# A graph layer with a routed feed-forward on one core: how beta is added to the tiles of x

## The chip, the cores and the metric

One Trainium2 chip, one of its cores. The metric is the device time of one execution in microseconds (us). A core has TensorE (PE; its weight loads are shown apart as PEld), VectorE (DVE), ScalarE (ACT), GpSimd (POOL) and SyncE (SP), which run side by side and wait for one another by semaphores, and DMA engines that move data between HBM and the core's memory (SBUF) when an engine issues a transfer.

## The reference, cut to what matters

```python
def reference(x, src, dst, ...):
    edge_index = jnp.stack([src, dst])                     # 20000 edges, 1250 nodes, 512 features
    x = x + gnn(layernorm(x), edge_index, ...)
    x = x + ffn(layernorm(x)[None], ...)[0]                # 64 experts, top 2, capacity 512 each
    return x

def gnn(h, edge_index, W_self, b_self, W_neigh, b_neigh, ln_gamma, ln_beta):
    msg = h[dst] @ W_neigh.T + b_neigh
    neigh = segment_sum(msg, src) / maximum(degree, 1)
    x = h + relu(h @ W_self.T + b_self + neigh)
    return (x - mean(x)) * rsqrt(var(x) + 1e-5) * ln_gamma + ln_beta
```

So the output of the first layer is x + normalised * gamma + beta: beta, a row of 512 numbers, is added to every node. The feed-forward uses one pair of weights for all experts; the experts decide only the gates and which tokens are dropped for capacity.

## The kernel before, in words

The 1250 nodes lie in ten tiles of 125 rows; all ten tiles of x stay in SBUF (x_all, loaded as 128 rows each, 125 used). Products are made in fp16 by parts (a high and a low half of each factor), so one product of a tile with a 512x512 weight is 13 matmuls of 512 columns: four chunks by three pairs of halves, and a bias.

The first stage (about 17 to 92 us) has two jobs that are woven into each other. For each tile t, TensorE makes the messages G(t) (L583 to L588, into p_G), turns h of tile t+1 (turn_h, L559), and makes the self part S(t) (the same lines, into p_S). In between it counts edges: the adjacency matrix of counts is built from one-hot rows. VectorE compares keys of a window of edges with a row of places (one_hots, L920): a pair of comparisons (hot_row, hot_col) for each of 55 duos, in a ring of six slots. A quad, two duos, is multiplied by TensorE in eight matmuls (count, L607) into a PSUM bank; ACT copies the quad to one of four staging slots (stage_counts, L433), SP writes it to DRAM (L297) and, when a tile's counts are all written, reads them back as rows of the adjacency (L303). How many quads stand ahead of and behind S(t) is written out by hand in two lists, BEFORE and AFTER; SP issues in the order of the quads and waits at L302 for the writing of all that a tile's read needs. TensorE's G(t) waits for the low half of the last message (g_lo, message_low), for S(t) ACT must have copied out the last one (s_done); count(m) waits for the one-hots of its duos and for the bank.

VectorE has in this stage, for each tile: the low halves (message_low, turned_low_h, L832), the statistics of x three tiles ahead (stats_x, L835, L836), and the one-hots of the next tile. In tiles 4 to 6 it splits further weights as well. A slot of the ring comes free with the count of the duo six earlier.

POOL makes, after some constants and one indirect gather of the edge windows (L352), a loop over the tiles (L367 to L371): three small operations for tile t+3 (ve, rstd and shift, L335 to L339), which ACT needs for h of tile t+3 (norm_x, L425); then it waits until h of tile t is made, so that nobody needs the old x any more, and adds beta, held as 128 equal rows (bet), to the tile of x in place (L371). All ten additions count up the semaphore xb_done. VectorE waits for all of them at L988, once, behind its last sums of counts and ahead of the degrees; after that come the ten neighbour sums (from 92 us, L708 and L709), the residuals, the two normalisations, the routing and the feed-forward. There x_all with beta is read at L1082 (gnn_out).

Rows 125 to 127 of a tile are loaded but never used.

Of the kernel before, what the change touches and what calls it, by code (L numbers as in the profile page):

```python
# [8 lines left out]
TILES = N_NODES // ROWS  # L9
# [44 lines left out]
def gnn_ffn(nc, x, windows, dst_samples, src, dst, w_neigh_t, w_self_t, biases, gamma, beta,  # L54
            router_t, w1_t, b1, w2_t, counts, out):
    f32, f16, i32, u32 = mybir.dt.float32, mybir.dt.float16, mybir.dt.int32, mybir.dt.uint32
    ALU, ACT, AX = mybir.AluOpType, mybir.ActivationFunctionType, mybir.AxisListType
# [7 lines left out]
    with ExitStack() as ctx:  # L65
        def sb(name, shape, dt=f32):
            return ctx.enter_context(nc.sbuf_tensor(name, shape, dt))
# [4 lines left out]
        def sem(name):  # L72
            return ctx.enter_context(nc.semaphore(name))

        x_all_rows = sb("x_all", [LOADED, TILES, DIM])
        x_all = x_all_rows[0:ROWS, :, :]
# [24 lines left out]
        bet_rows = sb("bet", [LOADED, DIM])  # L102
        gam, bet = gam_rows[0:ROWS, :], bet_rows[0:ROWS, :]
# [128 lines left out]
        var_done, rstd_done, shift_done, h_done, xb_done = sem("var_done"), sem("rstd_done"), sem("shift_done"), sem("h_done"), sem("xb_done")  # L232
# [82 lines left out]
        def _(pool):  # L315
# [17 lines left out]
            def inv_std(var_sem, rstd_sem, mean_var, v_e, r, t):  # L333
                pool.wait_ge(var_sem, t + 1)
                chain(pool.tensor_scalar(v_e[:, t % 2, :], mean_var[:, t % 2, 1:2], LN_EPS, None, ALU.add))  # L335
                pool.tensor_tensor(r[:, t % 2, :], v_e[:, t % 2, :], minus_half[:, 0:1], ALU.pow).then_inc(rstd_sem, 1)
                if t >= 2:
                    pool.wait_ge(rstd_sem, t + 1)
                    pool.tensor_scalar(shift[:, t % 2, :], mean_var[:, t % 2, 0:1], r[:, t % 2, :], -1.0,  # L339
                                       ALU.mult, ALU.mult).then_inc(shift_done, 1)  # L340
# [26 lines left out]
            for t in range(TILES):  # L367
                if t + 3 < TILES:
                    inv_std(var_done, rstd_done, mv, ve, rstd, t + 3)
                pool.wait_ge(h_done, t + 1)  # L370
                pool.tensor_tensor(x_all[:, t, :], x_all[:, t, :], bet[:, :], ALU.add).then_inc(xb_done, 1)  # L371

            def inv_std_of_squares(sq_sem, rstd_sem, squares, v_e, r, i):
                pool.wait_ge(sq_sem, i + 1)
# [444 lines left out]
        def _(dve):  # L819
# [165 lines left out]

            dve.wait_ge(s_done, TILES)
            dve.wait_ge(const_done, 10)
            dve.wait_ge(xb_done, TILES)  # L988

            def general_counts():  # L990

# [303 lines left out]
```

## Time and profile before

| what | value |
|---|---|
| median of 3 runs | 190.13 us (189.78 to 191.09) |
| the profiled execution | 190.38 us, its span 188.5 us |
| PE busy | 172.8 us, 92% |
| VectorE (DVE) busy | 154.5 us, 82% |
| ACT busy | 88.1 us, 47% |
| POOL busy | 53.4 us, 28% |

The span runs from the first to the last instruction; the execution's time has 1.9 us more around it. Busy times are shares of a span with several stages, and each stage has its own bound, so they don't tell by themselves which engine a stage waits for. Matmuls overlap one another, so that their durations add up to more than the time they take: the step from one start to the next tells what one costs. In the page's slices a digit is the busy share in tenths (9 is 90% or more); PEclk is the granted TensorE clock in tenths of full speed. In timelines a name in brackets at the end says how long the engine stood idle ahead of the instruction, and who ended that.

### The profile page before, as it was taken

The page shows a single profiled execution, that of the slowest core. Times are in us where ns is not written, and L with a number is a line of the kernel's source. Part 1 is how long each engine was busy: PE and PEld are TensorE (multiplying, and loading weights), DVE is VectorE, ACT ScalarE, POOL GpSimd, SP SyncE. Part 2 cuts the span into 40 slices and gives each one's busy share as a digit, 9 for nine tenths or more (in the row PEclk, how much of TensorE's full clock was granted, in tenths as well). Part 3 has the DMA queues.
Part 4 walks back from the last instruction along what each step waited for, and adds up shares of the span by engine and source line. Part 5 has one row for each costly group of instructions (what it writes and reads, how often), then busy time and mean ns, then how long its engine had stood idle before and what let it go on. Part 6 is the DMA issues. An engine that isn't in the chain of part 4 may idle for free.

```text
span 188.5 us, 3418 instructions
## 1 busy us (share of the span) xinstructions
PE 172.8 (92%) x1184; PEld 121.6 (65%) x1184; DVE 154.5 (82%) x420; ACT 88.1 (47%) x176; POOL 53.4 (28%) x99
## 2 busy tenths in 40 slices
PE   5999999999998995899989998999999999989960
PEld 3656567767676773477666665967777776766830
DVE  4688999999999999989406785894888689988882
ACT  3654375655454563143201342474385168477710
POOL 5581445055071429300001421112121121250000
PEclk9999999999999999799999999999999999999998
DMA  5944983545553363543320000000010110103033
GB/s 153 358 154 171 361 275 59 115 63 135 109 126 51 108 119 55 122 117 68 69 68 0 3 0 2 0 0 3 0 54 0 58 56 2 58 0 109 3 109 109
DMA packets 21564, 16.13 MB, mean 86 GB/s; under 512 B 15383, under 2 KB 16145, under 8 KB 21546
## 3 DMA queue, kind: packets, MB, share of 16 engines
q1 hardware_dynamic: 21342, 15.66, 31.3%
q8 instruction: 10, 0.16, 0.4%
q0 software_dynamic: 96, 0.23, 0.3%
q14 instruction: 8, 0.07, 0.1%
q10 hardware_dynamic: 108, 0.01, 0.0%
HBM read 10.02 MB, written 5.86 MB: 84 GB/s over the span
## 4 chain that ended last, share of the span: by engine, by line
DVE 45%; PE 29%; issue 6%; ACT 6%; DMA 6%; POOL 4%; SPq 1%; DVEq 1%; ACTq 0%
DVE hot_col L920 10%; DVE hot_row L920 10%; PE p_A L547 5%; POOL rstd L376 3%; DVE stats L835 3%; DVE wn_raw L832 3%; DMA wn_raw<-in_w_neigh_t 3%; PE p_S L708 2%; PE p_S L709 2%; DVE g_lo L832 2%; ACT wn_hi L477 2%; DVE x_all L1082 2%; DMA counts<-count_stage 2%; PE p_R L547 2%; DMA adj<-counts 2%
## 5 line engine op out<-in xcount | busy, mean ns | idle before, releaser
L920 DVE TENSOR_TENSOR hot_col<-places,key_col 128x504 f16<-128x504 f16 x55 | 26.7, 486 | 0.0
L920 DVE TENSOR_TENSOR hot_row<-places,key_col 128x480 f16<-128x480 f16 x55 | 26.0, 473 | 0.8 <-PE p_A L607 0.8
L375 POOL TENSOR_SCALAR ve<-squares 125x1 f32<-125x1 f32 x20 | 5.2, 259 | 73.5 <-ACT wn_hi L477 55.2
L607 PEld LDWEIGHTS p_A<-hot_col,hot_row 128*120 128x120 f16 x220 | 15.3, 133 | 6.9 <-DVE hot_col L920 3.2
L708 PE MATMUL p_G<-g_hi,adj 125*125 125x512 f16 x50 | 19.1, 381 | 0.6 <-DMA adj<-counts 0.6
L607 PE MATMUL p_A<-hot_col,hot_row 128*120 128x125 f16 x220 | 16.3, 219 | 3.4 <-DVE hot_col L920 3.0
L708 PE MATMUL p_S<-g_hi,adj 125*125 125x512 f16 x50 | 19.0, 380 | 0.0
L709 PE MATMUL p_S<-g_lo,adj 125*125 125x512 f16 x50 | 19.0, 379 | 0.0
L709 PE MATMUL p_G<-g_lo,adj 125*125 125x512 f16 x50 | 18.9, 379 | 0.0
L477 ACT ACTIVATE wn_hi<-wn_raw,neg_mean 125x512 f32<-125x512 f32 x10 | 7.2, 720 | 23.5 <-DVE neg_mean L829 23.5
L433 ACT ACTIVATE count_stage<-p_A 120x500 f16<-120x500 f32 (+1 forms) x28 | 14.9, 576 | 2.3 <-PE p_A L607 2.3
L449 ACT ACTIVATE s_all<-p_S 125x512 f32<-125x512 f32 x10 | 6.0, 597 | 20.2 <-PE p_S L588 19.3
L335 POOL TENSOR_SCALAR ve<-mv 125x1 f32<-125x1 f32 x10 | 5.0, 496 | 36.0 <-DVE mv L836 36.0
L583 PE MATMUL p_G<-wn_hi,hT 128*125 128x512 f16 x36 | 14.4, 399 | 0.5 <-DVE g_lo L832 0.5
L584 PE MATMUL p_G<-wn_lo,hT 128*125 128x512 f16 x36 | 14.4, 399 | 0.0
L371 POOL TENSOR_TENSOR x_all<-x_all,bet 125x512 f32<-125x512 f32 x10 | 14.1, 1418 | 0.0
L583 PE MATMUL p_S<-ws_hi,hT 128*125 128x512 f16 x36 | 13.6, 379 | 0.0
L584 PE MATMUL p_S<-ws_lo,hT 128*125 128x512 f16 x36 | 13.6, 378 | 0.0
L439 ACT ACTIVATE g_hi<-p_G 125x512 f16<-125x512 f32 x10 | 5.9, 595 | 16.3 <-PE p_G L588 14.7
L477 ACT ACTIVATE ws_hi<-x_all,neg_mean 125x512 f32<-125x512 f32 x10 | 7.2, 720 | 11.3 <-DVE neg_mean L829 11.3
L1082 DVE SCALAR_TENSOR_TENSOR x_all<-ws_raw,rstd,x_all 125x512 f32<-125x512 f32 x10 | 7.5, 751 | 6.0 <-POOL rstd L376 6.0
L376 POOL TENSOR_TENSOR rstd<-ve,minus_half 125x1 f32<-125x1 f32 x20 | 11.7, 583 | 1.7
(178 smaller groups left out, 433.8 us busy)
## 6 DMA issues: line engine op xcount, KB each, us to landing
counts<-count_stage SPq DMA_DIRECT2D x27, 117.2 KB, 4.0
adj<-counts SPq DMA_DIRECT2D x10, 312.5 KB, 3.6
x_all<-in_x SPq DMA_DIRECT2D x10, 256.0 KB, 7.0
result<-s_all SPq DMA_DIRECT2D x10, 224.0 KB
wn_raw<-in_w_neigh_t SPq DMA_DIRECT2D x4, 256.0 KB, 4.6
ws_raw<-in_w_self_t SPq DMA_DIRECT2D x4, 256.0 KB, 5.7
w_raw<-in_w_t SPq DMA_DIRECT2D x2, 512.0 KB, 7.8
result<-s_all SPq DMA_DIRECT2D x10, 26.0 KB
```

The source lines that it names most:

```text
L371: pool.tensor_tensor(x_all[:, t, :], x_all[:, t, :], bet[:, :], ALU.add).then_inc(xb_done, 1)
L376: pool.tensor_tensor(r[:, i % 2, :], v_e[:, i % 2, :], minus_half[:, 0:1], ALU.pow).then_inc(rstd_sem, 1)
L433: act.activation(count_stage[:, m % STAGE_SLOTS, 0:cols], p_A[m % 2][0:HOT_ROWS, 0:cols], ACT.Copy)\
L477: act.activation(square[:, i % 2, :], of, ACT.Square, bias=neg_mean[:, i % 2, :], accum_out=to[:, i % 2, :]).then_inc(done, 1)
L547: ins = pe.matmul(bank_ap, a(k), b(k), start=(k == 0 and m == 0), stop=(k == n_chunks - 1 and m == len(pairs_) - 1 and bias_pair is None))
L583: pe.matmul(to, hT_hi[:, t % 2, k, :], w_hi[:, k, :], start=(k == 0), stop=False)
L584: pe.matmul(to, hT_hi[:, t % 2, k, :], w_lo[:, k, :], start=False, stop=False)
L607: ins = pe.matmul(p_A[m % 2][0:HOT_ROWS, PART * (g % 4):PART * (g % 4 + 1)], hot_row[:, duo % HOT_SLOTS, at, :], hot_col[:, duo % HOT_SLOT ...
L708: pe.matmul(p_N[i % 2][0:ROWS, :], adj[:, b, src_tile], g_hi[:, b, :], start=(b == 0), stop=False)
L709: ins = pe.matmul(p_N[i % 2][0:ROWS, :], adj[:, b, src_tile], g_lo[:, b, :], start=False, stop=(b == TILES - 1))
L920: ins = dve.tensor_tensor(hot[:, q, :, :].rearrange("p c (r t) -> p c r t", t=2), places[:, 0:n].rearrange("p (r t) -> p r t", t=2).unsque ...
L1082: dve.scalar_tensor_tensor(out=x_all[:, i, :], in0=centred[:, u, :], scalar=rstd1[:, u, :], in1=x_all[:, i, :], op0=ALU.mult, op1=ALU.add, ...
```

## The change

POOL no longer adds beta itself. In the same place of its loop, behind the same wait, it issues a transfer from bet to the tile of x with an add as its accumulating operation: for each of the 128 rows, 512 numbers of 4 bytes are read from bet and added to what lies in x. Each transfer counts xb_done up by 16 when it has landed, so VectorE's one wait asks for 160 in place of 10. POOL goes on to the next tile's small operations when it has issued the transfer. The transfer covers 128 rows, the addition 125.

```diff
@@ POOL, loop over the tiles
                 pool.wait_ge(h_done, t + 1)
-                pool.tensor_tensor(x_all[:, t, :], x_all[:, t, :], bet[:, :], ALU.add).then_inc(xb_done, 1)
+                pool.dma_start(x_all_rows[:, t, :], bet_rows[:, :], accum_op=ALU.add).then_inc(xb_done, 16)
@@ VectorE, ahead of the degrees
             dve.wait_ge(const_done, 10)
-            dve.wait_ge(xb_done, TILES)
+            dve.wait_ge(xb_done, 16 * TILES)
```

## Rows read from the trace of the kernel before

**Rows 1.** The page's 40 equal slices of the span: busy tenths, granted TensorE clock.
```profile
PE   5999999999998995899989998999999999989960
...
DVE  4688999999999999989406785894888689988882
...
PEclk9999999999999999799999999999999999999998
```

**Rows 2.** The page's chain that ended last: shares of the span by line.
```profile
DVE hot_col L920 10%; DVE hot_row L920 10%; PE p_A L547 5%; POOL rstd L376 3%; DVE stats L835 3%; DVE wn_raw L832 3%; DMA wn_raw<-in_w_neigh_t 3%; PE p_S L708 2%; PE p_S L709 2%; DVE g_lo L832 2%; ACT wn_hi L477 2%; DVE x_all L1082 2%; DMA counts<-count_stage 2%; PE p_R L547 2%; DMA adj<-counts 2%
```

**Rows 3.** Timeline of POOL: start, us, engine, line, operation, [idle before, releaser].
```profile
30.59 1.44 POOL L371 TENSOR_TENSOR x_all<-x_all,bet 125x512 f32<-125x512 f32 x1
...
37.32 0.28 POOL L335 TENSOR_SCALAR ve<-mv 125x1 f32<-125x1 f32 x1 [5.29 <-DVE mv L836]
...
71.56 5.62 POOL L371 TENSOR_TENSOR x_all<-x_all,bet 125x512 f32<-125x512 f32 x4
```

**Rows 4.** Timeline of VectorE (DVE): one-hot comparisons beside POOL's additions.
```profile
30.50 0.41 DVE L920 TENSOR_TENSOR hot_col<-places,key_col 128x504 f16<-128x504 f16 x1
30.83 1.47 DVE L920 TENSOR_TENSOR hot_row<-places,key_col 128x480 f16<-128x480 f16 x1
32.22 0.41 DVE L920 TENSOR_TENSOR hot_col<-places,key_col 128x504 f16<-128x504 f16 x1
...
74.58 1.47 DVE L920 TENSOR_TENSOR hot_col<-places,key_col 128x504 f16<-128x504 f16 x1
```

**Rows 5.** Timeline of TensorE (PE): where products, counts and turns of tiles start.
```profile
17.29 0.38 PE L583 MATMUL p_G<-wn_hi,hT 128*125 128x512 f16 x1
...
20.55 0.65 PE L559 MATMUL p_T<-ident,h_all 125*128 125x125 f32 x4 [0.29 <-ACT h_all L425]
...
65.38 0.38 PE L583 MATMUL p_G<-wn_hi,hT 128*125 128x512 f16 x1
...
72.33 0.62 PE L607 MATMUL p_A<-hot_col,hot_row 128*120 128x125 f16 x8
...
76.11 0.44 PE L607 MATMUL p_A<-hot_col,hot_row 128*120 128x125 f16 x4 [2.29 <-DVE hot_col L920]
...
76.72 0.43 PE L583 MATMUL p_G<-wn_hi,hT 128*125 128x512 f16 x1 [0.16 <-DVE g_lo L832]
...
81.26 1.07 PE L607 MATMUL p_A<-hot_col,hot_row 128*120 128x125 f16 x16
...
82.17 0.59 PE L559 MATMUL p_T<-ident,h_all 125*128 125x125 f32 x4
...
82.60 0.38 PE L583 MATMUL p_S<-ws_hi,hT 128*125 128x512 f16 x1
...
92.16 0.38 PE L708 MATMUL p_G<-g_hi,adj 125*125 125x512 f16 x1
```

**Rows 6.** Timelines of POOL and VectorE: the indirect gather's issue, VectorE beside it.
```profile
7.97 1.97 POOL L352 DMA_INDIRECT adj<-in_windows,start_u  x1 [1.88 <-DVE start_u L829]
...
7.55 1.28 DVE L832 SCALAR_TENSOR_TENSOR wn_lo<-wn_raw,wn_hi 128x512 f16<-128x512 f32 x2
...
13.99 1.28 DVE L832 SCALAR_TENSOR_TENSOR ws_lo<-ws_raw,ws_hi 128x512 f16<-128x512 f32 x2
```

**Rows 7.** The page's DMA issues: KB each, median us from issue to landing.
```profile
counts<-count_stage SPq DMA_DIRECT2D x27, 117.2 KB, 4.0
...
adj<-in_windows,start_u POOLq DMA_INDIRECT x1, 5.2
```

**Rows 8.** Waits of ACT and of SP's queue for counts: total us, times, longest.
```profile
ACT count_stage L433 <- PE p_A L607: 2.3, 1, 2.3
...
SPq L302 <- DMA counts<-count_stage: 15.3, 11, 2.9
```

**Rows 9.** Timeline of VectorE: its last sums of counts, then the degrees.
```profile
90.56 1.65 DVE L937 TENSOR_TENSOR sum_of_counts<-sum_of_counts,adj 125x1250 f16<-125x1250 f16 x2
...
99.19 0.19 DVE L1044 TENSOR_REDUCE deg<-p_D 125x10 f32<-125x30 f32 x1 [6.97 <-PE p_D L641]
```

## The prediction

> **What bounds the kernel now.** I read the 40 slices first [rows 1]. In the message-and-count stage, from about 20 to about 92 us (slices 5 to 20, a slice being 4.7 us), VectorE and TensorE both stand at 9 through most slices, so the slices alone can't say which of them leads. TensorE dips to 5 in slice 16 (70.7 to 75.4 us) and its granted clock to 7 in slice 17. Then the chain of work [rows 2]: the two largest lines are VectorE's one-hot comparisons at L920, a tenth of the span each. So VectorE leads in this stage, and TensorE, though nearly full, follows.
>
> Why VectorE leads is in the timelines of POOL and VectorE, held side by side. POOL adds beta in 1.44 us at 30.59 and in four instructions without a gap from 71.56, 5.62 us together [rows 3]. VectorE's comparison at 30.50 is followed by the next after 0.33 us, its normal step; that next one, at 30.83, stands beside POOL's addition and takes 1.47 us, and its successor starts after 1.39 us [rows 4]. So a POOL addition stops VectorE until it is over, at a price of 1.39 - 0.33 = 1.06 us. In that timeline such long comparisons occur eight times; the first and the last are shown [rows 4]. The other two additions met something else: the first a small comparison of the valid edges, the last a copy out of PSUM that was not longer than its kind. Eight times 1.06 is 8.5 us of VectorE in a stretch (27 to 76 us) in which it has no idle time.
>
> What that costs the end is read from TensorE's steps [rows 5]. It goes from 17.29 (first product of tile 1) to 92.16 (first neighbour product): 74.9 us. What it needs without a wait: between 65.38 and 72.33 lie two products of h, a turn and two quads of counts, 6.95 us; two quads take 81.26 to 82.17 = 0.91, a turn 82.17 to 82.60 = 0.43, so one product takes (6.95 - 0.91 - 0.43)/2 = 2.80. By the code the stretch has 18 products, 8 turns and 27.5 quads: 50.5 + 3.4 + 12.5 = 66.4 us. So 8.5 us are lost there. 
>
> **The change part by part.** Removed: ten additions, 14 us of POOL, and with them eight stops of VectorE, 8.5 us. VectorE's own work from 27 to 76.7 us is then about 49.7 - 8.5 = 41.2 us; TensorE's is 49.7 less the losses in that stretch (3.5 + about 2.5 of the small pieces), some 43.7 us. So without the stops VectorE is ahead of TensorE by about 2.5 us, and TensorE becomes the bound. This agrees with what is seen now: 8.5 - 2.5 = 6.0 us lost up to 76.7, as found, before the clock's 1.7. The one-hot ring holds six pairs, three quads, so the room isn't lost from tile to tile by more than that. As no idle time is left at 73.8 to 76.1, the dip of the clock should go too, for before 72 us the stretch is granted full speed with TensorE full. The gain at TensorE is 8.5 less the 0.5 of the first turn, and less 0.3 which I leave for L687 and for restarts: 7.7 us.
>
> Added: ten transfers issued by POOL. POOL's issuing time for them isn't shown; the nearest row is its one indirect gather of 110 rows, whose issue takes 1.97 us [rows 6] and which lands 5.2 us after issue [rows 7]. I take 1.97 for the new ones, with no less than 0 and, from its landing time, no more than 5.2 as ends. At 1.97 POOL spends 0.5 us more per tile than with the addition, and it sits idle 5.29 us ahead of the next tile's ve [rows 3]; so the three small operations behind an issue (ve, rstd, shift for tile t+4), for which ACT's h and then TensorE's turn wait, aren't moved. That cover is gone if an issue takes more than 1.44 + 5.29 = 6.7 us.
>
> Does making the descriptors stop VectorE as an addition does? No row shows it beside f16 comparisons. The nearest: the gather's issue, 7.97 to 9.94, stands beside two VectorE operations with two operands in SBUF, which start at 7.55 and take 1.28 us together; the same pair at 13.99, with POOL still, takes 1.28 as well [rows 6]. So the cost is 0.00 there. The other end is the 1.06 of an addition, or, if the whole issue is held, 1.06 + (1.97 - 1.44) = 1.6 us. I take 0, the only row of such an issue; the ends go into the rivals. Up to 2.5/8 = 0.3 us each, TensorE wouldn't notice.
>
> The Trainium skill has two rules on this, and one speaks against the change. "SBUF — State Buffer", section "Who interferes with whom", says that a VectorE operation on two SBUF operands collides with POOL's reads only, and infers that making descriptors uses the write interface; by that rule the sum is 182.7, as the gather's row has it. The same page's section "SBUF: two separate sides" says that certain VectorE modes keep POOL from writing descriptors, so that transfers wait; by it issues and landing stretch, which is the way of rival (d), and the time 182.7 as long as the gate below holds, 197 in that rival's case. The gather's 1.97 us shows no such delay.
>
> The transfers themselves: 256 KB each of x read, of beta read and of x written, on engines that carry the counts out (117.2 KB, 4.0 us to landing) and the adjacency in [rows 7]. Staging has four slots at 66.4/27.5 = 2.4 us a quad, so 9.7 us to come round; 4.0 us of landing plus at most 2.9 us in which SP stands at a wait for an earlier one [rows 8] leaves over 2 us. I cost the competition at nothing, and up to 1 us per tile at the other end.
>
> Added wait: VectorE's gate on ten landed transfers (L988). Today VectorE finishes its sums at 92.2 and idles 6.97 us for the degrees until 99.19 [rows 9]; with 7.7 us gained the degrees come at 91.5. The last transfers are issued when POOL has served tile 9 and h of tile 9 is there, about 71 us by the new pace; three earlier ones go out just ahead, so the last issue ends by about 75 and lands by 79 (5.2 - 1.97 later). 12 us of cover. Behind the gate on VectorE are the degrees and everything of the second half.
>
> After 92 us nothing changes in kind; the last count's way out and back is as long as now and starts after the last addition transfer has landed. Sum: the profiled execution is 190.38 us, a span of 188.5 and 1.9 around it, and 0.25 above the median of the runs: 190.38 - 7.7 = 182.7 us.
>
> **The rivals.** (a) Making descriptors stops VectorE in part, by half of an addition: 8 x 0.53 = 4.2 us, of which 2.5 are covered; 1.7 lost, and up to 1.7 more if a gap lowers the clock again: 184.4 to 186.1. For it: POOL and VectorE plainly exclude one another here. Against: the gather's row.
> (b) It holds VectorE for the whole issue, 1.97 us: 0.53 us more than an addition, ten times, 5.3 us, with VectorE leading as now: 195.7. It decides at a hold of 1.44 us: below that faster, above slower. For it: the additions do just this. Against: the 0.00 us beside the gather.
> (c) The transfers delay the counts: up to 1 us in a tile that VectorE no longer hides, 2 to 5 us over the stage: 184.7 to 187.7. For it: four slots only, and two quads staged at once. Against: the only wait ahead of ACT's staging now is one of 2.3 us for TensorE [rows 8].
> (d) The issues are so slow that the gate comes late: nine transfers of P us and about 9 us of small operations after 30.59, and 3 to land: 43 + 9P. It passes the degrees' 91.5 at P = 5.4, and the time of before (99.2) at 6.2; at P = 7 the gate opens at 106 and the time is 197. For it: an accumulating transfer has to read two sources. Against: it is over three times the gather.
>
> **How the numbers follow.** Forecast 0.60, (a) 0.13, (c) 0.09, (b) 0.12, (d) 0.06. About 1% (1.9 us) is what a measurement of this kernel can tell from no change. Faster by over 1%: forecast, (a) and most of (c), 0.81. Within 1%: the part of (b) with a hold of 1.2 to 1.6 us and the end of (c), 0.06. Slower: the rest of (b), and (d), 0.13. The range goes from 181.5 (the runs before reach 0.6 under the profiled one, and the restarts may cost nothing) to 187.5, which takes in (a) and nearly all of (c): about 0.8.
>
> **What would show it.** Right: all 110 comparisons at L920 near 0.40 us; VectorE idle, waiting for TensorE's counts; TensorE's way from tile 1 to the first neighbour product near 67 us; no dip of the clock near 70 us; POOL issues of about 2 us; the second half unchanged. Wrong: comparisons of 1 us and more beside POOL's issues (a, b); ACT waiting for a staging slot (c); VectorE's degrees waiting for a transfer (d). Should TensorE keep its gaps though all comparisons are short, my claim that TensorE's own steps bound the stage is wrong.

## The result, and the profile after

The changed kernel takes 194.79 us (median of 4 runs, 193.97 to 196.17), the kernel before 189.99 us beside it: a ratio of 1.0255, with an interval of 1.0203 to 1.0308. It is slower by about 5 us, where 7.7 us less were forecast. The profiled execution took 194.13 us, its span is 192.3 us. Ratios, here and below, compare undisturbed runs alone, so where runs scatter a ratio needn't be the quotient of the medians.

The first half of the forecast is there. These are the page's groups of VectorE's comparisons (number of instructions, busy us, mean ns of one, idle before):

```profile
L920 DVE TENSOR_TENSOR hot_row<-places,key_col 128x480 f16<-128x480 f16 x55 | 21.9, 398 | 1.5 <-PE p_A L607 1.4
...
L920 DVE TENSOR_TENSOR hot_col<-places,key_col 128x504 f16<-128x504 f16 x55 | 22.6, 411 | 0.0
```

The means, 398 and 411 ns, are those of an undisturbed comparison, and the longest of all 110 takes 0.42 us; none of 1.4 us is left. POOL's timeline (start, us) shows the issues of its transfers, one here and three there,

```profile
29.41 0.92 POOL L371 DMA_DIRECT2D x_all<-bet  x1
...
67.05 2.72 POOL L371 DMA_DIRECT2D x_all<-bet  x3
```

and VectorE's timeline the comparisons beside the first of them, at 29.34 and 29.67, in steps of 0.33 us:

```profile
29.34 0.41 DVE L920 TENSOR_TENSOR hot_col<-places,key_col 128x504 f16<-128x504 f16 x1
...
29.67 0.40 DVE L920 TENSOR_TENSOR hot_row<-places,key_col 128x480 f16<-128x480 f16 x1
```

In [rows 3, 4] the same place had an addition of 1.44 us and a comparison of 1.47 us. An issue costs POOL 0.92 us (three take 2.72 together) and VectorE nothing: all ten issues stand beside comparisons. TensorE's steps answer to [rows 5] (its timeline; 85.94 is the first neighbour product, 101.05 the first of the second tile's):

```profile
17.00 0.38 PE L583 MATMUL p_G<-wn_hi,hT 128*125 128x512 f16 x1
...
85.94 0.38 PE L708 MATMUL p_G<-g_hi,adj 125*125 125x512 f16 x1
...
92.16 0.43 PE L708 MATMUL p_G<-g_hi,adj 125*125 125x512 f16 x1 [2.60 <-DMA adj<-counts]
...
96.98 0.69 PE L708 MATMUL p_G<-g_hi,adj 125*125 125x512 f16 x1 [4.18 <-DMA adj<-counts]
...
98.92 2.27 PE L641 MATMUL p_D<-ones,adj 125*125 125x1 f16 x20
...
101.05 0.67 PE L708 MATMUL p_S<-g_hi,adj 125*125 125x512 f16 x1
...
104.41 0.38 PE L708 MATMUL p_S<-g_hi,adj 125*125 125x512 f16 x1
```

From tile 1 to the first neighbour product it takes 85.94 - 17.00 = 68.9 us; before it was 74.9. So 5.9 us are gained in the stage, near the 7.7 forecast. They are given back behind it. From the first neighbour product to VectorE's degrees it was 99.19 - 92.16 = 7.0 us [rows 5, 9]; now the degrees come at 101.23, 15.3 us after the first product. In between TensorE waits 2.60 and 4.18 us for tiles 8 and 9 of the adjacency, and what follows the second wait runs slowly, at a granted clock of 0.51 from 96.9 to 104.4 us: the eight matmuls from 101.05 to 104.41 take 0.42 us each, where 0.22 is the step at full speed. The slices (PE, VectorE, granted clock, DMA) show both, PE at 1 in the slice of 91 to 96 us and the clock at 7, 5 and 6 there and in the two slices behind it:

```profile
PE   5999999999999999896189999999999999988960
...
DVE  4688999997998996491006774896789689888882
...
PEclk9999999999999999999756999999999999999997
...
DMA  5959996867596589573400000000010110103033
```

The sum: 5.9 us gained in the stage and 0.3 ahead of it, 8.3 lost up to the degrees, 1.8 behind them (the rest of the span, 192.3 - 101.23 = 91.1, was 188.5 - 99.19 = 89.3), together +3.9 against a span longer by 3.8.

What the adjacency waited for is in the page's chain by line: the writing-out of the counts, which held 2% in [rows 2].

```profile
DMA counts<-count_stage 21%; PE p_A L547 5%; PE p_S L708 4%; PE p_S L709 4%; PE p_G L708 3%; PE p_G L709 2%; PE p_A L607 2%; PE p_S L649 2%; PE p_S L583 2%; PE p_S L587 2%; PE p_S L584 2%; POOL rstd L376 2%; PE p_T L559 2%; DVE wn_raw L832 2%; PE p_D L641 2%
```

The waits (total us, times, longest) answer to [rows 8]:

```profile
ACT count_stage L433 <- DMA counts<-count_stage: 12.4, 7, 3.8
...
PE p_G L708 <- DMA adj<-counts: 6.8, 2, 4.2
...
SPq L302 <- DMA counts<-count_stage: 34.0, 14, 4.7
```

In the kernel before, TensorE's wait was this:

```profile
PE p_G L708 <- DMA adj<-counts: 0.6, 1, 0.6
```

ACT now waits for a free staging slot, which it never did, and SP stands 34.0 us at the waits for earlier writings, where it was 15.3. The last quads show how this piles up. TensorE, ACT and SP, in this order:

```profile
82.85 0.44 PE L607 MATMUL p_A<-hot_col,hot_row 128*120 128x125 f16 x4
```

```profile
82.21 1.06 ACT L433 ACTIVATE count_stage<-p_A 120x500 f16<-120x500 f32 x2 [2.02 <-DMA counts<-count_stage]
...
87.58 0.38 ACT L433 ACTIVATE count_stage<-p_A 120x250 f16<-120x250 f32 x1 [3.81 <-DMA counts<-count_stage]
```

```profile
82.21 0.34 SPq L303 DMA_DIRECT2D adj<-counts  x1
...
82.60 1.61 SPq L297 DMA_DIRECT2D counts<-count_stage  x3
...
89.02 0.34 SPq L303 DMA_DIRECT2D adj<-counts  x1
...
89.40 0.96 SPq L297 DMA_DIRECT2D counts<-count_stage  x2
...
94.10 0.34 SPq L303 DMA_DIRECT2D adj<-counts  x1
```

TensorE counts the last quad at 82.85. ACT can't stage it until 87.58, after 3.81 us without a slot. SP has stood at the wait for tile 8's last writing until 89.02 and only then sends out the quads that lie ready; they have to land before tile 9 is read at 94.10, and it is back at 97. The page's queue and DMA issues (KB each, us to landing) show what else the DMA engines now carry:

```profile
q0 software_dynamic: 1536, 2.85, 8.8%
...
counts<-count_stage SPq DMA_DIRECT2D x27, 117.2 KB, 5.2
...
x_all<-bet POOLq DMA_DIRECT2D x10, 256.0 KB, 5.4
```

Counts took 4.0 us to land [rows 7] and take 5.2 now, both in the median; the longest took 5.9 and takes 7.7.

### The profile page after: what moved, and what is told of

It reads as the page before. It is cut to its first block, busy times and chain, and to the rows that moved or that the text cites. A ratio compares the mean times of both kernels' runs of the same rounds, so it can differ in the third digit from the quotient of the medians.

```text
span 192.3 us, 3418 instructions
## 1 busy us (share of the span) xinstructions
PE 173.5 (90%) x1184; PEld 122.7 (64%) x1184; DVE 145.7 (76%) x420; ACT 88.2 (46%) x176; POOL 48.3 (25%) x99
## 4 chain that ended last, share of the span: by engine, by line
PE 46%; DMA 22%; DVE 12%; ACT 6%; issue 5%; POOL 4%; SPq 2%; DVEq 1%; ACTq 0%; POOLq 0%
DMA counts<-count_stage 21%; PE p_A L547 5%; PE p_S L708 4%; PE p_S L709 4%; PE p_G L708 3%; PE p_G L709 2%; PE p_A L607 2%; PE p_S L649 2%; PE p_S L583 2%; PE p_S L587 2%; PE p_S L584 2%; POOL rstd L376 2%; PE p_T L559 2%; DVE wn_raw L832 2%; PE p_D L641 2%
## 5 line engine op out<-in xcount | busy, mean ns | idle before, releaser
L920 DVE TENSOR_TENSOR hot_row<-places,key_col 128x480 f16<-128x480 f16 x55 | 21.9, 398 | 1.5 <-PE p_A L607 1.4
L920 DVE TENSOR_TENSOR hot_col<-places,key_col 128x504 f16<-128x504 f16 x55 | 22.6, 411 | 0.0
L433 ACT ACTIVATE count_stage<-p_A 120x500 f16<-120x500 f32 (+1 forms) x28 | 15.2, 576 | 12.4 <-DMA counts<-count_stage 12.4
L708 PE MATMUL p_S<-g_hi,adj 125*125 125x512 f16 x50 | 20.0, 400 | 0.0
L709 PE MATMUL p_S<-g_lo,adj 125*125 125x512 f16 x50 | 19.8, 397 | 0.0
L607 PE MATMUL p_A<-hot_col,hot_row 128*120 128x125 f16 x220 | 15.6, 219 | 1.0 <-ACT count_stage L433 0.9
L708 PEld LDWEIGHTS p_G<-g_hi,adj 125*125 125x125 f16 x50 | 6.9, 138 | 11.4 <-DMA adj<-counts 7.7
L583 PE MATMUL p_G<-wn_hi,hT 128*125 128x512 f16 x36 | 13.7, 381 | 0.0
L584 PE MATMUL p_G<-wn_lo,hT 128*125 128x512 f16 x36 | 13.6, 379 | 0.0
L547 PE MATMUL p_A<-xT,w_hi 128*128 128x250 f16 (+1 forms) x80 | 12.0, 259 | 0.0
L376 POOL TENSOR_TENSOR rstd<-ve,minus_half 125x1 f32<-125x1 f32 x20 | 11.0, 550 | 1.7
```

What stands on the lines that cost most here:

```text
L376: pool.tensor_tensor(r[:, i % 2, :], v_e[:, i % 2, :], minus_half[:, 0:1], ALU.pow).then_inc(rstd_sem, 1)
L433: act.activation(count_stage[:, m % STAGE_SLOTS, 0:cols], p_A[m % 2][0:HOT_ROWS, 0:cols], ACT.Copy)\
L547: ins = pe.matmul(bank_ap, a(k), b(k), start=(k == 0 and m == 0), stop=(k == n_chunks - 1 and m == len(pairs_) - 1 and bias_pair is None))
L583: pe.matmul(to, hT_hi[:, t % 2, k, :], w_hi[:, k, :], start=(k == 0), stop=False)
L584: pe.matmul(to, hT_hi[:, t % 2, k, :], w_lo[:, k, :], start=False, stop=False)
L607: ins = pe.matmul(p_A[m % 2][0:HOT_ROWS, PART * (g % 4):PART * (g % 4 + 1)], hot_row[:, duo % HOT_SLOTS, at, :], hot_col[:, duo % HOT_SLOT ...
```

## The experiments

Two theories stood first. Theory 1: the transfers take the DMA engines from the counts. Theory 2: the way of the counts can't follow a faster TensorE, whoever else uses the DMA engines. Each run is compared with the kernel before, timed on the same chip beside it. The cuts of code show what a run changes in the changed kernel, or in another where the text names it; `...` stands for lines left out.

**No beta at all.**

```diff
-                pool.dma_start(x_all_rows[:, t, :], bet_rows[:, :], accum_op=ALU.add).then_inc(xb_done, 16)
...
-            dve.wait_ge(xb_done, 16 * TILES)
```

> The transfers and VectorE's gate on them are left out, so beta is not added to x. Theory 1 (the transfers take the DMA engines from the writing-out of the counts): without them TensorE keeps its faster pace and the adjacency comes back in time: about 182.7 us, TensorE's wait for the last read of the adjacency near 0.6 us as before, ACT never waiting for a staging slot. Theory 2 (pace: the way of the counts through four staging slots and SP can't follow a faster TensorE, whoever else uses the DMA engines): 188 us or more, with several us of waiting for the adjacency and ACT waiting for slots.

187.0 us (185.34 to 188.82), ratio 0.983 (0.976 to 0.990). Between the two: the transfers cost some 7 to 8 us, but without them 3 us are gained, not 7.7. Its TensorE timeline goes from 16.66, tile 1's first product, to 83.93, the first neighbour product, so the stage itself is as short as forecast, then a wait, then steps of 0.43 us:

```profile
83.93 0.38 PE L707 MATMUL p_G<-g_hi,adj 125*125 125x512 f16 x1
...
90.71 0.69 PE L707 MATMUL p_G<-g_hi,adj 125*125 125x512 f16 x1 [2.73 <-DMA adj<-counts]
...
95.24 0.63 PE L708 MATMUL p_S<-g_lo,adj 125*125 125x512 f16 x1
...
95.67 0.63 PE L707 MATMUL p_S<-g_hi,adj 125*125 125x512 f16 x1
```

SP's waits for landed counts are longer than the 15.3 us of before, too:

```profile
SPq L302 <- DMA counts<-count_stage: 22.9, 12, 4.3
```

So both theories are true in part: 2.73 us of waiting for the last tile of the adjacency, the lower clock behind it, and 7.6 of SP's 18.7 added us are there without a single transfer. This trace is of the slowest of the four runs, 188.82 us; the run with all transfers late, below, shows the same wait.

**A plain transfer in place of the accumulating one.**

```diff
-                pool.dma_start(x_all_rows[:, t, :], bet_rows[:, :], accum_op=ALU.add).then_inc(xb_done, 16)
+                pool.dma_start(x_all_rows[:, t, :], bet_rows[:, :]).then_inc(xb_done, 16)
```

> The same ten transfers from POOL with the accumulating operation taken away: each overwrites its tile of x with beta (so x is lost to the later layers), 256 KB read and 256 KB written. If any transfer of this size costs the counts what was lost: 193 to 195 us. If the add is what makes them dear: at most 187 us, and a visibly smaller share of the DMA engines for POOL's queue.

187.81 us (184.96 to 189.84; too scattered for a ratio), near the run without beta. All four runs are below the 193.97 us of the changed kernel's fastest, so it is the add that is dear. The page's queue and counts of this run:

```profile
q0 software_dynamic: 896, 2.85, 4.6%
...
counts<-count_stage SPq DMA_DIRECT2D x27, 117.2 KB, 4.3
```

Of 186.0 us, 4.6% is 8.6 us of all 16 engines; of 192.3 us, 8.8% is 16.9. Less the gather's 0.6 (0.3% of 188.5 before) that is an estimate of 0.8 us for a plain transfer and 1.6 us for an accumulating one; the counts' landing is at 4.3 us against 5.2.

**All transfers after the counts.** `add_beta(t)` issues the transfer for tile t, with a semaphore of its own, `xb_in[t]`.

```diff
-                pool.dma_start(x_all_rows[:, t, :], bet_rows[:, :], accum_op=ALU.add).then_inc(xb_done, 16)
...
+            pool.wait_ge(h_done, TILES)
+            pool.wait_ge(counts_in[TILES - 1], 16)
+            for t in range(0, 4):
+                add_beta(t)
...
+                if i + 4 < TILES:
+                    add_beta(i + 4)
...
-            dve.wait_ge(xb_done, 16 * TILES)
...
+                dve.wait_ge(xb_in[i], 16)
```

> All ten accumulating transfers are issued only when the last tile of the adjacency has been read back (four ahead of the first normalisation of the second half, one behind each pair of POOL's small operations there), a semaphore for each tile, waited for where VectorE reads that tile of x. Theory 1: the counts have the DMA engines to themselves: 182.5 to 184 us, faster than both kernels. Theory 2: 188 us or more, as in the run without beta. If POOL's issues delay the small operations of the second half instead: first normalisation waiting over 1 us more for rstd than before, and 185 us or more.

187.54 us (187.0 to 187.76), ratio 0.988 (0.984 to 0.992): as without beta, so theory 1 is not enough. TensorE's wait for the last tile is as without beta, and ACT's staging and SP's queue show where it comes from:

```profile
91.03 0.64 PE L717 MATMUL p_G<-g_hi,adj 125*125 125x512 f16 x1 [2.55 <-DMA adj<-counts]
```

```profile
78.37 1.06 ACT L442 ACTIVATE count_stage<-p_A 120x500 f16<-120x500 f32 x2
```

```profile
82.38 0.34 SPq L304 DMA_DIRECT2D adj<-counts  x1
...
82.77 2.46 SPq L298 DMA_DIRECT2D counts<-count_stage  x2
```

Two quads are staged from 78.37 to 79.4, but SP is at the wait of tile 8's read, which it issues at 82.38, and sends the second of them out at 82.77 only: 3.4 us lost on the way of the last counts, on SP alone.

**Only the last four transfers after the counts.** The same edit, with tiles 0 to 5 left in the loop:

```diff
+                if t < 6:
+                    pool.wait_ge(h_done, t + 1)
+                    add_beta(t)
...
+            for t in range(6, 10):
+                add_beta(t)
```

> Tiles 0 to 5 get beta in the loop as in the changed kernel, tiles 6 to 9 only when the last tile of the adjacency has been read back, all with a semaphore for each tile. If the four transfers at once (67 to 72 us) do the harm: about 183 to 185 us. If each transfer costs the counts the same: six tenths of the loss remain, about 189 to 190 us.

188.23 us, with runs from 185.51 to 192.17, ratio 0.984 (0.975 to 0.992): not distinct from all transfers late. This points to the four that go out from 67 us as the ones that carried most of the loss, but runs that scatter over 6.7 us don't show it. The 183 to 185 us named for this case missed, as it took the transfers for the only cause.

**SP reads back two quads later.** This and the next two stand on the kernel with all transfers late.

```diff
-                while tile < TILES and (4 * m >= PER_TILE * (tile + 1) or m == QUADS - 1):
+                while tile < TILES and (4 * m >= PER_TILE * (tile + 1) + 8 or m == QUADS - 1):
```

> The late transfers, and on SP the reading back of a tile's counts is issued two quads later, so that SP no longer stands at the wait for a read while staged counts are ready to be written (the last but one quad was staged at 79.4 us and issued at 82.8 in the run with late transfers). If that order on SP is what makes the last counts late: the last quad but one goes out at about 79.5, the last at 82.5, TensorE waits 1 us or less for the adjacency, its clock doesn't fall at 90 us, 183 to 184.5 us. If the landing times themselves (4 to 5 us out, 3 back) are the limit: about 187 us, as with late transfers alone.

182.6 us (182.3 to 183.9), ratio 0.964 (0.957 to 0.970). Staging (ACT), SP and TensorE:

```profile
77.82 1.06 ACT L442 ACTIVATE count_stage<-p_A 120x500 f16<-120x500 f32 x2
...
81.54 0.37 ACT L442 ACTIVATE count_stage<-p_A 120x250 f16<-120x250 f32 x1
```

```profile
78.43 3.82 SPq L298 DMA_DIRECT2D counts<-count_stage  x3
...
82.37 3.65 SPq L304 DMA_DIRECT2D adj<-counts  x2
```

```profile
83.88 0.38 PE L717 MATMUL p_G<-g_hi,adj 125*125 125x512 f16 x1
...
88.60 0.43 PE L717 MATMUL p_G<-g_hi,adj 125*125 125x512 f16 x1 [0.67 <-DMA adj<-counts]
```

The quads staged from 77.82 go out from 78.43 on, the last three within 3.82 us; the wait for the last tile of the adjacency is 0.67 us, and the clock doesn't fall behind it. This is the prediction's 182.7, with one line of SP's order added to the change and the transfers issued late.

**The last quad earlier on TensorE.**

```diff
-BEFORE = [0, 0, 1, 2, 1, 2, 1, 2, 2, 1]
-AFTER = [0, 2, 2, 2, 2, 2, 2, 2, 2, 0]
+BEFORE = [0, 0, 1, 2, 1, 2, 1, 2, 2, 0]
+AFTER = [0, 2, 2, 2, 2, 2, 2, 2, 3, 0]
...
-                    for _ in range(2 * AFTER[t + 1]):
+                    for _ in range(min(2 * AFTER[t + 1], DUOS - duo)):
```

> The late transfers, and the last quad of counts (half a quad) moved from behind G(9) to ahead of it, 2.8 us earlier on TensorE; SP's order as before. If SP's order is the limit: the last counts go out at most 1.6 us earlier, 185.5 to 187 us. If the lateness of the last count is the limit: TensorE's wait for the adjacency falls below 0.5 us, 183 to 184 us.

185.84 us (185.28 to 186.91), ratio 0.978 (0.973 to 0.983): SP's order is the larger limit. Counting the last quad earlier gains 1.7 us on the late transfers and leaves TensorE a wait of 2.9 us for the adjacency; SP's order alone gains 4.9.

**Both edits, with late transfers.**

> The late transfers with both edits, SP's later reads and the last quad earlier. Theory (TensorE's own steps are the bound of the stage once the way of the counts is not late): no wait for the adjacency, no fall of the clock at 90 us, 182.5 to 183.5 us, the prediction's sum. If something else holds the stage: 185 us or more.

183.17 us (182.17 to 183.56), ratio 0.963 (0.958 to 0.969): no wait for the adjacency is left at all, and no more is gained than by SP's order alone.

**Both edits, with the transfers in the stage.**

> The changed kernel with its ten transfers inside the stage, and both edits. If the transfers lengthen the landing of the counts so that ACT waits for staging slots: ACT still waits 5 us or more for slots, 187 to 192 us. If only the order at the end made it slow: 183 to 184.5 us.

183.71 us (183.24 to 184.11), ratio 0.967 (0.962 to 0.972). The expectation for theory 1 fell: with the transfers where the change puts them, ACT waits 3.4 us for slots, not 5 or more, and hardly anything is lost.

**SP's order alone, on the changed kernel and on the kernel before.** The one-line edit of SP's later reads, in each.

> The changed kernel, transfers in the stage and all, with one edit alone: SP issues the reading back of a tile's counts two quads later. If SP's order turned longer landings into late counts: 183 to 185 us, near the run with both edits. If the last quad's place was needed too: 187 us or more.

184.94 us (182.75 to 186.97), ratio 0.967 (0.960 to 0.974). One line of SP turns a loss of 5 us into a gain of 5 to 6. Its waits:

```profile
ACT count_stage L433 <- DMA counts<-count_stage: 1.7, 3, 1.0
...
PE p_G L708 <- DMA adj<-counts: 2.1, 2, 1.9
...
SPq L302 <- DMA counts<-count_stage: 6.0, 2, 4.0
```

SP's 34.0 us at L302 are 6.0, ACT's 12.4 are 1.7, TensorE's 6.8 are 2.1, though a count's landing, 4.7 us, is still longer than before.

> The kernel before with POOL's additions, and SP's later reads alone. If VectorE's stops by POOL bound the stage there, the order on SP is worth nothing: 189 to 191 us. If SP's order held the kernel before as well: 186 us or less.

190.18 us, ratio 1.001 (0.998 to 1.004): nothing. The order was no limit as long as POOL stopped VectorE.

**Eight staging slots, SP's order as it was.**

```diff
-STAGE_SLOTS = 4
+STAGE_SLOTS = 8
```

> The changed kernel with eight staging slots in place of four, SP's order as it was. If ACT's waits for a slot (12.4 us) carried the loss: those waits gone and 187 us or less. If SP standing at its waits is the cause, more slots only lengthen the line ahead of SP: ACT doesn't wait, TensorE still waits 4 us or more for the adjacency, 190 to 195 us.

190.56 us (189.09 to 193.28), ratio 1.002 (0.999 to 1.005). ACT has no wait for a slot, yet TensorE's wait is there, 4.1 us of it for tile 9:

```profile
PE p_G L708 <- DMA adj<-counts: 4.5, 2, 4.1
...
SPq L302 <- DMA counts<-count_stage: 24.0, 12, 5.1
```

```profile
counts<-count_stage SPq DMA_DIRECT2D x27, 117.2 KB, 4.2
```

More slots are worth about 4 us of the changed kernel's 194.79; SP's later reads, which cut ACT's waits for slots to 1.7 us as well, are worth 10. The counts land in 4.2 us here, as without beta, though all ten transfers run beside them: how much of the 5.2 us is the transfers by themselves, and how much is how the four slots bunch the writes, stays open. With SP's later reads the landing is 4.7 us with the transfers in the stage and 3.6 with late ones.

**No beta and SP's later reads.**

> No beta at all (neither additions nor transfers, so it is missing from x) and SP's later reads: the floor of this stage. If late transfers cost nothing any more, the same as the run with late transfers and later reads, 182 to 183 us. If they still cost the second half something: 181 us or less.

184.06 us in the median of four runs, three of them from 182.19 to 184.46; the fourth, 223.09 us at a granted clock of 0.765 over the whole span, is not in the ratio, 0.964 (0.956 to 0.972). As with late transfers and later reads: late transfers cost nothing that can be measured. The clock fell here once more, to 0.51 from 90.9 to 94.4 us, though TensorE had waited only 0.28 us for the adjacency; ahead of it stand the thirty one-column products of the degrees, as they do in runs without a fall. So a long wait isn't the only thing that comes ahead of a fall, and part of the scatter between runs may be the clock.

## Why the prediction was wrong, point by point

- "A POOL addition stops VectorE": right. With the additions gone every comparison is near 0.40 us.
- "I take 0" for the descriptors beside the f16 comparisons: right: ten issues stood beside comparisons of 0.38 to 0.42 us, so rivals (a) and (b) fell. The Trainium skill, "SBUF — State Buffer", section "Who interferes with whom", infers that making descriptors doesn't collide with a tensor_tensor on two SBUF operands. The trace agrees: beside the ten issues no comparison took over 0.42 us. The issues took POOL 0.93 us in the median, so rival (d) fell too, and the 1.97 us taken from the gather was twice too long. The Trainium skill, "SBUF — State Buffer", section "SBUF: two separate sides", has POOL kept from writing descriptors while VectorE runs certain modes. No such delay is seen at 0.93 us; which modes VectorE ran in, no row shows.
- "TensorE becomes the bound", 67 us for its way through the stage: right where the counts have a free way (from 16.66 to 83.93, 67.3 us, without beta); 68.9 in the changed kernel, where TensorE waited 0.93 us for ACT's staging. The check given for it, 8.5 - 2.5 = 6.0 us lost "as found", is none, as the 2.5 was itself worked out from the 6.0; what carried the step was the sum of TensorE's own products, turns and quads.
- "I cost the competition at nothing": this step failed. It set the median landing, 4.0 us, and the longest wait of SP, 2.9, against the 9.7 us in which four slots come round, as if both stayed as they were. With SP's order as it is, the transfers cost 7.3 to 7.8 us (194.79 against 187.54 with late transfers and 187.0 without). An accumulating transfer takes about 1.6 us of all DMA engines, landings went to 5.2 us, and SP, which takes reads and writes in one line, stood 34.0 us in place of 15.3, of which 22.9 came at TensorE's faster pace alone. That SP's line made the cost this large is shown: with its reads two quads later the same ten transfers leave 184.94 us, against 184.06 without any. Rival (c) named the mechanism, and ACT's waits for slots were its sign, but it was priced for the stage (2 to 5 us); most of it was paid behind it.
- "After 92 us nothing changes in kind; the last count's way out and back is as long as now": this failed too, and by itself costs about 4.5 us (187.0 to 187.5 without competition, against 182.7). The way of the counts didn't move up by 7.7 us with TensorE, as SP's reads stood ahead of its last writes. Without transfers the last quad was staged 8.2 us earlier than before (81.58 against 89.82 us), but the last read went out only 6.1 earlier (87.86 against 93.92). In the profile of before TensorE already waited 0.6 us for the last read, so the hidden chain lay close behind the shown one.
- "The dip of the clock should go": the one near 77 us went; another came behind the wait of 4.18 us. From 96.9 to 104.4 us the granted clock was 0.51, an estimated 3.7 us of the loss.
- The gate on ten landed transfers (L988) cost nothing, as forecast: VectorE's degrees waited 13.9 us for TensorE.

## What to carry to other kernels

When the leading engine is relieved, replay every chain that feeds the end of the stage at the new pace, queue by queue: a wait of 15 us in total on SP that hides today can be the next bound. In an in-order queue put the writes that others wait for ahead of reads that have time. Work moved from an engine to DMA is not free where the DMA engines carry a chain of their own; move it to a stretch where they are idle.

## What the runs showed of the hardware

- An accumulating SBUF-to-SBUF transfer of 256 KB took 1.6 us of all 16 DMA engines, a plain one 0.8, both estimated from the queue's share of the span.
- The issue of an accumulating transfer of 128 rows took POOL 0.93 us in the median, that of a plain one 0.63. The accumulating ones didn't slow f16 comparisons of VectorE beside it (0.40 us each), while an addition of 1.44 us on POOL held one up for 1.06 us.
- Behind waits of 2.55 us (late transfers), 2.73 (without beta) and 4.18 (the changed kernel) TensorE ran at once at steps of 0.43 us, the lower of its two levels, 1.2 GHz, until 97.8, 99.9 and 104.4 us. Behind a wait of 0.67 us (SP's later reads) it ran at full speed. Waits don't settle it alone: without beta and with later reads the clock fell behind a wait of 0.28 us and the one-column products.
